# Two-layer network: attention as one stream, routing's wait used for its loads, and layer 1's output matrix inside the last network

## The edit

Attention's buffers are opened before routing, and routing's blocks call hooks that issue attention's first loads, build its constants and split Wo. Attention then runs 512 head steps without a loop over batches; X_AT below is 18. Persistent keys of the second batch are written to each key slot as it comes free; persistent values exist once per batch. Queries have three buffers. The two persistent transposes and the transpose of the inverse sums become one turn that takes one of the two transpose banks. `phase_similarity` and `phase_ffn` become one fully unrolled `phase_last`: matrices, bias and comb are computed at steps inside the first group of a batch and stay on the chip; down weights are loaded and split block by block in the first group; psG and psU have one bank each (two before), two banks serve matrices and projections. The experts' code is unchanged.

```diff
-def phase_route(nc, env):
+def phase_route(nc, env, first_loads, first_built, first_split):
...
+            first_built(pool)
 
         @block.sync
         def _(sp):
+            first_loads(sp)
             sp.wait_ge(c_ready, 9)
...
         @block.scalar
         def _(act):
+            first_split(act)
...
 def phase_attend(nc, env):
...
+        def first_loads(sp):
+            load_queries(sp, 0)
...
+            sp.wait_ge(cleared, 1)
+            load_keys(sp, 0)
             for i in range(4):
                 sp.dma_start(mask[i][:, :], env.mask[i]).then_inc(mask_in, 16)
             sp.dma_start(wraw[:, :, :], env.Wo.rearrange("(c p) n -> p c n", p=P)).then_inc(wo_in, 16)
+            for u in range(1, QR):
+                load_queries(sp, u)
+                load_keys(sp, u)
...
+        phase_route(nc, env, first_loads, first_built, first_split)
...
-                    for offset, what in ((12, lambda u: pers_turn(u, 0)), (14, lambda u: pers_values(u, 0)),
-                                         (18, lambda u: pers_turn(u, 1)), (20, lambda u: pers_values(u, 1)),
-                                         (20, spread), (25, project)):
+                if (u := tile_of(s, X_AT)) is not None:
+                    turn_sums(u)
+                if (u := tile_of(s, X_AT + 2)) is not None:
+                    pers_values(u)
+                    spread(u)
+                for c in range(KC):
+                    if (u := tile_of(s, X_AT + 8 + c)) is not None:
+                        project(u, c)
...
+            def turn_sums(u):
+                pe.wait_ge(pp_ready, 2 * u + 2)
+                pe.wait_ge(rl_ready, u + 1)
+                bank_free(u, HH)
+                for i, src in enumerate((pp[0], pp[1], rl[u % 2])):
+                    ins = pe.transpose(bank(u, HH)[:, i * P:(i + 1) * P], src[:, :], env.ident[:, :])
+                ins.then_inc(x_full, 1)
...
-            with dve.Fori(0, B) as b:
-                body(b * BT)
...
-                    for offset, what in ((16, invert), (22, divide), (23, out_lo), (27, finish)):
+                if (u := tile_of(s, X_AT - 3)) is not None:
+                    invert(u)
+                if s < N:
+                    copy_out(s)
+                if (u := tile_of(s, X_AT + 4)) is not None:
+                    divide(u)
+                if (u := tile_of(s, X_AT + 5)) is not None:
+                    out_lo(u)
+                if (u := tile_of(s, X_AT + 12)) is not None:
+                    finish(u)
...
+def phase_last(nc, env):
+    M_AT, C_AT, COMB_AT, A_AT = 12, 24, 26, 30
...
+            def gate_up(g, m, a):
+                q = g * NB + m
+                if a == 0:
+                    pe.wait_ge(gu_split, q + 1)
+                    if m == 0:
+                        pe.wait_ge(x2_in[g % 2], 32 * GT * (g // 2 + 1))
+                    if q:
+                        pe.wait_ge(sg_ready, q)
+                elif q:
+                    pe.wait_ge(h_ready, q)
+                for c in range(KC):
+                    ins = mm3(pe, (psG, psU)[a][:, :], [gu[q % 2][h][:, c, a, :] for h in range(2)],
+                              [x2[g % 2][h][:, c, :] for h in range(2)], c == 0, c == KC - 1)
+                ins.then_inc((g_full, u_full)[a], 1)
...
+            for g, k, before in steps():
+                if g is not None and k % 3 < 2:
+                    gate_up(g, k // 3, k % 3)
+                elif k % 3 == 2 and g is not None and g * NB + k // 3:
+                    down_of(g * NB + k // 3 - 1)
...
+                if (u := use_at(g, k, "matrix")) is not None:
+                    matrix(u)
+                if (u := use_at(g, k, "bias")) is not None:
+                    bias(u)
...
+                if (u := use_at(g, k, "tile")) is not None:
+                    product(u)
...
-        phase_similarity(nc, env)
-        phase_ffn(nc, env, "d", env.xT1_d, FB, P, env.wgu1, env.down1, env.out, True)
+        phase_last(nc, env)
```

More of the change, by code:

```diff
@@ L628, in _ @@
                 dve.tensor_copy(env.wslot[:, h * IDROW:(h + 1) * IDROW], pt[:, h, P:P + IDROW])
[L631 to L657, removed]
 def phase_attend(nc, env):
     ctx, sb, ps, sem = scope(nc)
-    U = BT
     R = 4
-    N = U * NH
+    QR = 3
+    N = TILES * NH
     HH = NH // 2
@@ L681, in phase_attend @@
     with ctx:
-        qs = [sb(f"a_q{i}", [ST, NH, P], F32R) for i in range(2)]
+        qs = [sb(f"a_q{i}", [ST, NH, P], F32R) for i in range(QR)]
         ks = sb("a_k", [ST, R, NH, KW], F32R)
@@ L695, in phase_attend @@
[L695 to L701, removed]
+        rl = [sb(f"a_rl{i}", [P, P]) for i in range(2)]
         wo = [sb(f"a_wo{h}", [P, KC, D], F32R) for h in range(2)]
         wraw = sb("a_wraw", [P, KC, D])
-        y = [sb(f"a_y{i}", [P, D]) for i in range(2)]
@@ L716, in phase_attend @@
[L716 to L720, removed]
+        k_once, v_once, mask_in, wo_in = sem("a_k_once"), sem("a_v_once"), sem("a_mask_in"), sem("a_wo_in")
@@ L721, in phase_attend @@
+        cleared, vp_low, pers_ready = sem("a_cleared"), sem("a_vp_low"), sem("a_pers_ready")
+        wo_hi, wo_split = sem("a_wo_hi"), sem("a_wo_split")
+        q_in = [sem(f"a_q_in{i}") for i in range(QR)]
         kv_in = [sem(f"a_kv_in{i}") for i in range(R)]
@@ new lines, in first_split @@
+        def first_split(act):
+            act.wait_ge(wo_in, 16)
+            act.activation(wo[0][:, :, :], wraw[:, :, :], ACT.Copy).then_inc(wo_hi, 1)
+        phase_route(nc, env, first_loads, first_built, first_split)
+        PERS = R + 2 * B
+        sm = [sb(f"a_sm{i}", [P, W]) for i in range(SR)]
+        nmax = [sb(f"a_nmax{i}", [P, 1]) for i in range(SR)]
+        pr = [sb(f"a_pr{i}", [P, HH, W]) for i in range(2)]
+        pT = [sb(f"a_pT{i}", [P, 4 * P]) for i in range(TR)]
+        pp = [sb(f"a_pp{i}", [P, P]) for i in range(2)]
@@ new lines, in phase_attend @@
+        xT = [sb(f"a_xT{i}", [P, 3 * P]) for i in range(2)]
+        rs = [sb(f"a_rs{i}", [P, NH]) for i in range(2)]
+        rb = sb("a_rb", [P, KC, P])
+        o = sb("a_o", [P, KC, P])
+        oT = [sb(f"a_oT{h}", [P, KC, P], F32R) for h in range(2)]
+        y = [sb(f"a_y{i}", [P, D]) for i in range(2)]
+        slot6 = [sb(f"a_slot6{i}", [P, TOPK], I32) for i in range(2)]
+        pair = [sb(f"a_pair{i}", [P, TOPK, 2]) for i in range(2)]
+        psS = [ps(f"a_psS{i}", [P, 2 * KW]) for i in range(SR)]
@@ new lines, in phase_attend @@
+        psP = [ps(f"a_psP{i}", [P, 4 * P]) for i in range(2)]
+        psO = [ps(f"a_psO{i}", [P, NGR, P]) for i in range(2)]
+        psXY = ps("a_psXY", [P, D])
+        psR = psXY[:, :].rearrange("p (c k) -> p c k", c=KC)
+        block = ctx.enter_context(nc.Block())
+        X_AT = 18
+        turns = []
+        for s in range(N + X_AT):
+            if s < N and s % 2:
+                turns.append((s // NH, s % NH // 2))
+            if s >= X_AT and (s - X_AT) % NH == 0:
+                turns.append(((s - X_AT) // NH, HH))
@@ new lines, in phase_attend, with copied_out, bank, tile_of @@
+        order = {t: i for i, t in enumerate(turns)}
+        def copied_out(eng, u, p):
+            if p == HH:
+                eng.wait_ge(x_out, u + 1)
+            elif p in ON_DVE:
+                eng.wait_ge(pT_dve, u * len(ON_DVE) + ON_DVE.index(p) + 1)
+            else:
+                eng.wait_ge(pT_act, u * len(ON_ACT) + ON_ACT.index(p) + 1)
+        def bank(u, p):
+            return psP[order[u, p] % 2]
+        STEPS = range(N + 32 - NH)
+        def tile_of(s, offset):
+            u, rest = divmod(s - offset, NH)
+            return u if rest == 0 and 0 <= u < TILES else None
@@ new lines, in _, with score @@
+            pe.wait_ge(cleared, 6)
+            def score(s):
+                u, h = divmod(s, NH)
+                if h == 0:
+                    pe.wait_ge(q_in[u % QR], 48 * (u // QR + 1))
+                    pe.wait_ge(kv_in[u % R], 64 * (u // R + 1))
+                    if u == 0:
+                        pe.wait_ge(pers_ready, PERS)
+                    if BT <= u < BT + R:
+                        pe.wait_ge(pers_ready, PERS + u - BT + 1)
+                if s >= SR:
+                    pe.wait_ge(s_used, s - SR + 1)
+                lo, hi = slots(u)
+                pe.matmul(psS[s % SR][:, :].rearrange("p (a k) -> p a k", a=2), qs[u % QR][:, h, :],
+                          ks[:, lo:hi + 1:hi - lo, h, :], start=True, stop=True).then_inc(s_full, 1)
@@ new lines, in bank_free, with turn @@
+            def bank_free(u, p):
+                i = order[u, p]
+                if i >= 2:
+                    copied_out(pe, *turns[i - 2])
+            def turn(s):
+                u, h = divmod(s, NH)
+                p = h // 2
+                pe.wait_ge(p_ready, s + 1)
+                if h % 2 == 0:
+                    return
+                bank_free(u, p)
+                for hh in (h - 1, h):
+                    for c in range(2):
```

(208 more changed lines are left out.)

1005 lines of the change are left out of this document (371 added, 634 removed).

## The program it belongs to

```python
x = L0_attn_x                                  # (2, 2048, 512) f32
xn = layernorm(x)
s = windowed_attention(xn)                     # 16 heads of 32; key ki for query qi if ki <= qi and (qi-ki < 128 or ki < 16)
                                               # softmax(q @ k * scale) @ v, then @ Wo
g = silu(moe0(xn))                             # 32 experts of 352, top 6 in 2 of 4 groups, plus a shared network of 704
x = x + s * g
xn = layernorm(x)
# layer 1 "attention": A = 0.5 * sum_t(cos_sim(K) * cos_sim(V)) + 0.5, one row of 512 per batch
Xn = layernorm(xn) * gamma + beta
Q = (Xn @ W_in + b_in)[..., :512]
s = (A * Q) @ W_out + b_out + xn
# layer 1 network: two-matrix gated network of 2048, plus one of 256 weighted per token by comb
g = silu((silu(xn @ sh_gate.T) * (xn @ sh_up.T)) @ sh_down.T + comb * mlp(xn, r_gate, r_up, r_down))
out = x + s * g
```

## Where the time went without the edit

| what | value |
|---|---|
| time, median of 3 runs | 4780.0 us (4772.49 to 4780.84) |
| the profiled execution's own time | 4768.42 us |
| its span | 4766.7 us |
| PE (TensorE matmul) busy | 4248.5 us, 89% |
| DVE (VectorE) busy | 2093.9 us, 44% |
| ACT (ScalarE) busy | 1667.4 us, 35% |
| POOL (GpSimd) busy | 1218.2 us, 26% |

### Profiler output for the unedited kernel

How to read it: one execution, slowest core, us unless ns; L and a number is a source line. 1 busy time by engine, 2 the same in 40 slices (tenths; PEclk the granted TensorE clock), 3 DMA queues, 4 the chain that set the end, 5 groups by cost and what they waited for, 6 DMA issues and landing times. The chain is left out here.

```text
span 4766.7 us, 72770 instructions
## 1 busy us (share of the span) xinstructions
PE 4248.5 (89%) x23087; PEld 3574.1 (75%) x23088; DVE 2093.9 (44%) x4013; ACT 1667.4 (35%) x3289; POOL 1218.2 (26%) x1802
## 2 busy tenths in 40 slices
PE   6964878869999999999995999998579999999998
PEld 5853666648888888888883777776368888888887
DVE  3455656644444444444442454453223334333333
ACT  2213656633333343343331333332123232222222
POOL 0002444424444444444441133333100000000000
PEclk8877999979999999999997999998789999999999
DMA  5775665645555555555543444332232323332321
GB/s 196 270 263 94 116 125 100 116 108 111 127 112 122 116 128 122 116 127 116 123 93 101 162 143 148 128 129 79 97 124 87 93 78 95 106 95 75 97 89 62
DMA packets 353789, 570.56 MB, mean 120 GB/s; under 512 B 33218, under 2 KB 199266, under 8 KB 348324
## 3 DMA queue, kind: packets, MB, share of 16 engines
q1 hardware_dynamic: 285124, 403.37, 29.5%
q0 software_dynamic: 68448, 164.35, 16.1%
HBM read 388.56 MB, written 179.06 MB: 119 GB/s over the span
## 5 line engine op out<-in xcount | busy, mean ns | idle before, releaser
L1485 POOL DMA_INDIRECT acc_d<-e_yw,e_to x208 | 331.7, 1595 | 361.8 <-ACT e_yw L1602 349.1
L1344 DVE TENSOR_TENSOR d_h<-d_sg,d_psU 128x512 f32<-128x512 f32 x144 | 99.0, 688 | 619.2 <-ACT d_sg L1302 619.2
L1211 POOL DMA_DIRECT2D out<-d_res x32 | 17.3, 542 | 1266.9 <-DVE d_res L1370 1205.2
L971 ACT ACTIVATE a_pr<-a_sm,a_nmax 128x272 f32<-128x272 f32 x512 | 263.8, 516 | 184.8 <-DVE a_nmax L1032 184.1
L1302 ACT ACTIVATE d_sg<-d_psG 128x512 f32<-128x512 f32 x144 | 86.1, 598 | 649.4 <-PE d_psU L108 649.3
L106 PE MATMUL e_psG<-e_gu,e_xT 128*128 128x352 f32 x832 | 286.7, 345 | 28.5 <-DVE e_xT L1650 28.3
L1032 DVE CUSTOM_DVE_ANT_0 a_sm<-a_psS,a_mask 128x272 f32<-128x272 f32 x512 | 213.1, 433 | 200.4 <-issue 175.1
L106 PE MATMUL d_psG<-d_x,d_gu 128*128 128x512 f32 x576 | 225.4, 391 | 65.4 <-DMA d_cmb<-comb_d 65.4
L1658 DVE TENSOR_TENSOR e_h<-e_sg,e_psU 128x352 f32<-128x352 f32 x208 | 108.4, 521 | 390.4 <-ACT e_sg L1615 390.4
L108 PE MATMUL e_psU<-e_gu,e_xT 128*128 128x352 f32 x832 | 268.6, 323 | 0.0
L106 PE MATMUL e_psU<-e_gu,e_xT 128*128 128x352 f32 x832 | 268.6, 323 | 0.0
(11 more groups left out here) (386 smaller groups left out, 11799.0 us busy)
## 6 DMA issues: line engine op xcount, KB each, us to landing
d_raw_gu<-in_wgu SPq DMA_DIRECT2D x146, 512.0 KB, 3.5
qk_d<-f_qk SPq DMA_DIRECT2D x32, 1024.0 KB
a_q<-qk_d SPq DMA_DIRECT2D x96, 256.0 KB, 5.4
a_k<-qk_d SPq DMA_DIRECT2D x96, 256.0 KB
e_rawgu<-in_w_gate SPq DMA_DIRECT2D x32, 704.0 KB, 6.0
e_rawgu<-in_w_up SPq DMA_DIRECT2D x32, 704.0 KB, 6.1
b_gu_raw<-in_wgu SPq DMA_DIRECT2D x40, 512.0 KB, 3.8
xT_d<-f_xT SPq DMA_DIRECT2D x16, 1024.0 KB
```

The source lines that it names most:

```text
L971: act.activation(pr[half][:, h % HH, :], sm[s % SR][:, :], ACT.Exp, bias=nmax[s % SR][:, :], scale=-1.0, accum_out=rs[u % 2][:, h:h + 1]). ...
L1344: ins = dve.tensor_tensor(hv[m % 2][0:k, :], sg[m % 2][0:k, :], psU[m % 2][0:k, :], ALU.mult)
L1485: pool.indirect_dma_start(env.acc_d, bass.IndirectOffsetOnAxis(ap=to[:, :].bitcast(U32), axis=0), yw[:, :], None, compute_op=ALU.add).then ...
```

## On the chip

Run time went down by 3.0%.

The changed kernel takes 4630.43 us (median of 4 runs, 4629.37 to 4635.45) against 4777.69 us (4 runs, 4772.49 to 4780.84): a ratio of 0.9695, 95% interval 0.9678 to 0.9712. That is 147 us less; 134 us were forecast.

What follows compares the result with a forecast made beforehand. TensorE was taken as the busy engine, waiting on others in attention and without a gap in the last network. Terms of 22 + 17 + 33 + 62 = 134 us off 4780; predicted 4648 us, range 4612 to 4688.

Steps and rivals of the forecast that it cites:

- the last stage: Similarity and last network: 93 us sooner start, about 35 us of products back, tail may lose 4; 62 us off.
- 93 us sooner: Last network could start about 18 us behind the mixing stage, near 3395 instead of 3488 us.
- 35 us of products back: Last network: about 35 us of matrix products come back inside the stream.
- the tail may lose 4: End of the last network: the tail may lose 4 us, within 62 us off for the stage.
- the start: Attention's first score, at 413.7 us behind the value load: loads issued under routing take 22 us off.
- the batch boundary: Attention between its two batches: one stream drops the drain and the 12.9 us wait for persistent values; 17 us off.
- the steady part of attention: Within the batches: projection one to four steps later, inverse two ahead; 33 us off nearly 60 us of TensorE idle time.

## Afterwards

### Why the prediction was right, and where a step of it failed

**The outcome and its main cause.** The kernel became 147 us faster (4777.7 to 4630.4 us). The largest part is TensorE's idle time ahead of the last network: from the end of mixing to the network's first product 113.6 us before and 12.7 us after, with 39.6 us added behind it, where the matrix products that used to fill part of the gap now run. Matrices no longer go through memory between two phases, and down weights are no longer all loaded and split first: of the 65.4 us in which TensorE waited ahead of the old network, about 15 went to the stores and the end of the similarity phase, 31 to the down weights, and 19 to the first gate weights, tokens and comb. These parts were not run apart. With the old similarity phase and last network put back alone the kernel took 4694.9 us, and the stage 1394 us in place of 1330. The rest is attention: it starts 28.7 us sooner, its batch boundary costs 25.7 us less, and its other tiles 25.4 us less.

**Right: the last stage, though its terms were off.** The forecast was 93 us sooner, 35 us of products back, and 4 us off the tail: 62 us ("the tail may lose 4" must be read as a shorter tail, or the sum would be 54). Measured were 100.9, 39.6 and 0.9: 62.1 us. The first product ran 12.7 us behind mixing where 18 were assumed, the matrix products cost what the old trace had shown for them (38.7 us) and not 35, and the tail gave almost nothing. That the total is so close is luck: these errors cancel. The single gate and up banks cost nothing: 979.8 of 980 us busy.

**Right: the start, undersized.** 22 us were forecast for loads issued under routing; the first score came 28.7 us sooner. Of these, 3.6 us are no effect of the change, as routing began and ended that much sooner behind an untouched phase. With the first loads, constants and Wo's split put back behind routing the first score came 15.0 us later and attention ended 21.6 us later. The zero stores, now behind the loads, did not hold routing up: it took 62 us before and after.

**Right in kind, undersized: the batch boundary.** 17 us were forecast from the 12.9 us wait for the second batch's persistent values and the thin stretch around it; the spacing of the two tiles around it fell from 42.7 to 17.0 us, 25.7 us. The size was read from a window of 40 us, while the thin stretch reached past it on both sides. The spacing of the tiles would have given 42.7 - 17.7 = 25 us before the change was run. This part is read from the traces; no run put the loop over batches back alone.

**Failed: the steady part of attention.** The forecast took 33 us, a bit over half of "nearly 60 us" of idle time, most of it the projection's waits for the output halves (43.3 us), by moving the projection later and the inverse sooner. The measured gain is 25.4 us (3.5 of it in the last tile's drain), and it isn't from there. That wait is still 33.7 us, with 27.6 us of new waits for banks. With the projection whole and a step sooner again, tiles were 17.1 us apart in place of 17.0; with the inverse two steps later, 17.0. Adding up TensorE's waits was the wrong sum: the later inverse raised one wait to 34.5 us and another vanished, at the same period. And the forecast had no term for the clock: over attention the same 4576 matmul records took 513.2 us of busy time before and 484.0 after, at a mean granted clock of 0.94 and 0.99, while idle time fell by 20.6 us, 12.9 of them the wait at the boundary.

What the steady gain depends on is when data come and when GpSimd serves. In the old kernel TensorE waited 15.5 us for GpSimd's gathers and 10.0 us for loads inside the stream; after the change neither shows. With the old loads alone (two query buffers, each load behind the values of two tiles before) tiles were 18.1 us apart and attention ended 35.6 us later. With GpSimd's old order (all six scatters and the store ahead of the second gather, each waited for) and the projection whole and a step sooner they were 17.45 us apart, with the old loads added 18.0 and irregular, near the old kernel (17.7). So the gain needs both; that they account for the old kernel's own 25 us in the same shares isn't shown. The new arrangement suffers more from late loads: they cost 27.1 us of waits in 30 tiles with the old loads put back, and 10.0 us in 9 in the old kernel. The clock's share of the steady gain is an estimate of 16 us (0.97 granted before, 1.00 after, over some 530 us). The change also puts the transposes of two heads into one step, which was not run apart; it was in place in the run at 18.0 us, so it doesn't give the gain by itself.

A dip of the clock followed pauses of TensorE: after a wait of 1.83 us at 467 us it ran nearly 7 us mostly at 1.2 GHz. The Trainium skill, "TensorE: Matmul & The Clock Gate", section "A second HAM failure mode: psum-queue depth-cycling", describes a bf16 kernel in which short, frequent pauses between groups of matmuls send the clock back and forth between its two levels. The old kernel's trace looks like that: 17 of its 59 stretches of 10 us between 420 and 1010 us are below full clock, four of them at the batch boundary, with full ones between them. The run with the old loads does not, since 30 waits of up to 1.9 us left every stretch between 420 and 930 us at full clock.

The Trainium skill, "Trainium Kernel Development and Optimization", section "Best Practices", advises double buffers so that loads overlap the work. By the runs here two query buffers were not enough at this pace when each load waited for the values of two tiles before; whether the number of buffers or the release of the load counts more was not run apart.

**The whole.** 134 us off were forecast against 147 by medians and 133 by the two profiled runs; the time, 4630.4 us, is 18 below the forecast 4648 and inside the range. In the profiled pair the steady term was too large by 8, the boundary and the start too small by 9 and 7, and 8 us went to the unchanged middle. That the sum meets 133 so closely is luck of these signs.

### What to carry to other kernels

Look first for stretches in which the busiest engine has nothing: a stage boundary that waits for loads and splits (113.6 us to 12.7 here) was worth more here than all waits inside the steady loop, and the work moved in between the products of the next stage came back only at about its own length (38.7 us before, 39.6 after). In a steady loop judge by the spacing of its tiles, not by the sum of an engine's waits: here irregular spacing, with its quickest tiles already at the new period, pointed to late data and a late helper engine, and to the clock. When an output is moved later, check what stands behind it in the in-order queue that serves it: with GpSimd serving the store ahead of its next gather, attention ended 74.5 us later with the copy-out at step 30, and 10.9 us later with it at 27.

### What was not expected of the hardware

- Waits of similar length did different things to the clock. The wait of 1.83 us above was followed by the lower level, but 27.1 us of waits spread over 30 tiles, up to 1.9 us each, left the granted clock at full. In the old kernel the projection's wait of 1.29 us, which stands in nearly every tile, was followed by the lower level at 530, 762 and 872 us (stretches of 2 us at 0.50 to 0.60) and by none in most other tiles. So the length of the last wait alone doesn't tell whether a dip follows.
- The same untouched code between attention and the end of mixing took 2354.9 to 2370.8 us over ten profiled kernels, a spread as large as the smaller terms of this study. A term under some 15 us is better read inside its own stage than from the whole time.
- Between 320 and 385 us the queues moved 16.6 MB, attention's first loads and the zero stores together, beneath a routing of 62 us (321 to 383; 325 to 387 before) that did not become longer.
